# A banded recurrence beside weight quantisation: the scan's initial value from PSUM, and fewer waits per VectorE instruction

## The chip, the cores and the metric

The kernel runs on the 8 cores of one Trainium2 chip. The batch of 16 is split, two items to a core, and the cores do not talk to each other. The metric is the device time in microseconds of the slowest core.

## What is computed

Cut to what matters here (per batch item; `a` is the context, `b` the layer-normalised `x`):

```python
D = sqrt(max(aa + bb - 2 a @ b.T, 0))               # 512 x 512 distances
# dynamic time warping, row by row
r[i, j] = D[i, j] + min(r[i-1, j], r[i, j-1], r[i-1, j-1])
# walk back from (511, 511): diagonal, up or left, whichever is least
i_idx, j_idx, valid = backtrack(r)
x = x + zeros.at[j_idx].add(a[i_idx] * valid)
# feed-forward with blockwise FP4 quantise-dequantise (blocks of 16)
fp4_linear = lambda x, w: einsum('bsk,nk->bsn', fp4(x), fp4(w))
h = silu(fp4_linear(ln(x), w_gate)) * fp4_linear(ln(x), w_up)
x = x + fp4_linear(h, w_down)                        # hidden size 1408
```

## The kernel before

The kernel has four stages.

**Distances.** Both distance matrices are computed with split fp16 matmuls and stored to a table in HBM.

**Forward recurrence** (`recurrence`). The 512 columns are cut into 32 bands of 16 columns, so that 32 bands x 2 batch items lie on 64 partitions. Each band runs 4 rows (`LAG`) behind the band to its left. One step `s` therefore works on one row of every band, and there are 512 + 4 x 31 = 636 steps. A step is two VectorE instructions. Min (L543) takes the smaller of the row above and the row above shifted by one, into `u`. The scan (L549) runs along the 16 columns: state = min(state, u) + D. Column 0 of `u` and of `R` stands for the neighbouring band's last column. It gets there by a way round: after every second step TensorE multiplies the last column of two finished rows with a shift matrix (L591, into the PSUM tile `f_edge`), which moves each band's value to the partitions of the next band, and ScalarE copies the two values into column 0 of `u` (L622), adding `big_edge` for the first band. The scan has the constant BIG as its initial value.

**Backward path** (`path`). The same shape in fp16: min's place is taken by a comparison (L746, into `b_nv`), the scan (L750) marks which cells lie on the path, the edge goes by L790 and L810. A "min" in what follows is L543 or L746. There are again 636 steps.

**Feed-forward.** It quantises activations and multiplies. It begins when the path is known.

The work that sets the order in the two middle stages is written by hand. Steps are taken in chunks of 8. Behind each min, and behind each scan, there is one place for a **filler**: a piece of the weights' quantisation (class `Weights`, on 128x64 pieces: p_max, p_div, p_inv, p_a, p_scaled), or, behind the scans of steps 1, 3 and 5 of a chunk, a piece of a chunk's after-work: forward the three steps of the direction codes (`compare`: f_over L521, f_above L527, kr L532), backward the two of the counts (b_X L729, b_red L734). Not every place has a filler: there are 34 weight tiles, 4 chunks to each, and some places of a chunk stay empty. TensorE's and ScalarE's queues have their own parts of the quantisation between the edge instructions (p_turn L1075 and L1082; the relu and identity of L1048 and L1052; the evacuations of L1058 and L1065).

```python
            if q % 2 and s + 1 < ROWS:
                dve.wait_ge(placed, (s + 1) // 2)
```

Of the kernel before, what the change touches and what calls it, by code (L numbers as in the profile page):

```python
# [447 lines left out]
class Rings:  # L448
# [14 lines left out]
    def fill(self, pool, c):  # L463
# [5 lines left out]
        self.nc.gpsimd.tensor_copy(self.R[:, BODY - 1, 0:1], c["zero_edge"][0:PD, :]).then_inc(self.filled, 1)  # L469

# [11 lines left out]
def late_groups(chunk):  # L482

    return [g for g in range(CB - 1) if (S + LAG * g) // CH == chunk]

def recurrence(nc, es, block, table, rings, kr, gr, late, codes_ready, path_room, c, fill, stored):

    def sem(name):  # L490
# [6 lines left out]
    (min_done, row_done, shifted, placed, over_done, above_done, codes_done, turns_summed, turns_kept) = (  # L497
        sem(n) for n in ("min_done", "row_done", "shifted", "placed", "over_done", "above_done", "codes_done",
# [14 lines left out]
    def compare(dve, chunk, step):  # L513
# [22 lines left out]
    def _(dve):  # L536
        dve.wait_ge(d_loaded[0], 16)
        dve.wait_ge(placed, 1)
        for s in range(ROWS):
# [4 lines left out]
                                    R[:, (r - 1) % BODY, 0:CW], ALU.min).then_inc(min_done, 1)  # L544
            fill.vector(dve, chunk, 2 * q)
            if q == CH - 1 and chunk + 1 < CHUNKS_:
                dve.wait_ge(d_loaded[(chunk + 1) % NCH], (chunk + 1) // NCH * 16 + 16)
            dve.wait_ge(min_done, s + 1)
            nc.vector.tensor_tensor_scan(R[:, r, 0:1 + CW], u[:, r % (2 * CH), :], Dr[:, r, :],  # L549
                                         BIG, ALU.min, ALU.add).then_inc(row_done, 1)  # L550
            if q in CODE_ROWS and chunk:
                compare(dve, chunk - 1, CODE_ROWS.index(q))
            else:
                fill.vector(dve, chunk, 2 * q + 1)
            if q % 2 and s + 1 < ROWS:

                dve.wait_ge(placed, (s + 1) // 2)
# [15 lines left out]
    def _(pe):  # L573
# [25 lines left out]
    def _(act):  # L599
        act.sem_inc(placed, 1)  # L600

        def after(group):

            act.wait_ge(codes_done, (S + LAG * group) // CH + 1)
# [69 lines left out]
class PathRoom:  # L674
# [13 lines left out]
    def clear(self, pool, gr):  # L688
        for t, v in ((self.N[:, :, :], 0.0), (self.nv[:, :, :], 0.0), (self.red[:, :], 0.0),
                     (gr[:, 0, 0:1], 0.0), (gr[:, 0, 1:1 + CW], 1.0)):  # L690
            self.nc.gpsimd.memset(t, v).then_inc(self.cleared, 1)
# [5 lines left out]
def path(nc, es, block, kr, gr, codes_ready, room, c, out_counts, fill, early, x, ctx_in):  # L697

    def sem(name):  # L700
# [5 lines left out]
    (nv_done, row_done, shifted, placed, x_done, sum_done, cnt_ready, cnt_out) = (  # L706
        sem(n) for n in ("nv_done", "row_done", "shifted", "placed", "x_done", "sum_done", "cnt_ready", "cnt_out"))
# [9 lines left out]
    def _(dve):  # L717
        dve.wait_ge(start_ready, CLEARED)

        def counts(chunk, step):  # L720
# [5 lines left out]
            if step == 0:  # L726
                if chunk:
                    dve.wait_ge(sum_done, chunk)
                nc.vector.tensor_tensor(X[:, 0:rows, :], N[:, lo:lo + rows, 0:1 + CW], gr[:, slot:slot + rows, :],  # L729
                                        ALU.mult).then_inc(x_done, 1)  # L730
            else:
                dve.wait_ge(x_done, chunk + 1)
# [8 lines left out]
        dve.wait_ge(placed, skipped // 2)  # L741
        for done in range(skipped, SLOTS):
# [17 lines left out]
            if q % 2 and done + 1 < SLOTS:  # L760

# [905 lines left out]
```

## Time and profile before

| | us |
|---|---|
| median of 3 runs | 923.94 (922.82 to 924.34) |
| the profiled execution, its own time | 923.79 |
| its span, slowest core (cores: 920.0 to 922.1) | 922.1 |
| VectorE busy | 805.7 (87%), 4916 instructions |
| TensorE matmul busy | 571.4 (62%) |
| ScalarE busy | 378.9 (41%) |
| GpSimd busy | 93.1 (10%) |

The span is the time from the first to the last instruction that the profiler saw on a core; the execution's own time is slightly longer. Busy time counts an engine once where two of its instructions overlap. A group's line in the profile gives the line of code and the engine, the operation, the tiles as output<-inputs, their shape, the count, the busy time, the mean duration of one in ns, and the idle time ahead of it.

### The profile page before, as it was taken

The numbers are of one execution on the slowest core, as the hardware profiler recorded it, in microseconds if no ns is written. First come the engines' busy times: TensorE is split into PE (matmuls) and PEld (weight loads), VectorE is DVE, ScalarE is ACT, GpSimd is POOL, SyncE is SP. The second block draws the span as 40 slices with busy tenths as digits, with TensorE's granted clock in tenths as the row PEclk, the third lists the DMA queues.
The fourth block names the chain that finished last, engine by engine and source line by source line (L and its number), as shares of the span: only waits on it lengthen the run. The fifth ranks groups of instructions, "written<-read, shape, count | busy, mean of one in ns | idle before, by whom it ended". The sixth has DMA issues, their size and how long they took to land. (4 is left out here: it accounts for less than half of the span.)

```text
span 922.1 us, 14597 instructions; the slowest of 8 cores (920.0 to 922.1 us)
## 1 busy us (share of the span) xinstructions
PE 571.4 (62%) x3024; PEld 341.9 (37%) x3024; DVE 805.7 (87%) x4916; ACT 378.9 (41%) x1168; POOL 93.1 (10%) x108
## 2 busy tenths in 40 slices
PE   4934666666676666443434343432246979999997
PEld 2413444444444444332323232321132435445553
DVE  6869999999999999999999999888867897887894
ACT  2834454454545465644444444432311222323331
POOL 3320000000000000000000000000004363321221
PEclk9965555555555555555555555555556989999999
DMA  7372211111111112200000000000001000000000
GB/s 238 36 63 34 32 20 33 21 30 23 20 33 20 33 22 44 79 12 21 12 21 12 20 21 1 1 1 0 1 26 44 12 12 23 23 12 13 12 12 23
DMA packets 85814, 25.82 MB, mean 28 GB/s; under 512 B 76128, under 2 KB 76640, under 8 KB 85664
## 3 DMA queue, kind: packets, MB, share of 16 engines
q1 hardware_dynamic: 85728, 24.90, 13.4%
q14 instruction: 59, 0.48, 0.3%
q8 instruction: 27, 0.44, 0.2%
HBM read 19.66 MB, written 5.23 MB: 27 GB/s over the span
## 5 line engine op out<-in xcount | busy, mean ns | idle before, releaser
L591 PE MATMUL f_edge<-f_R,shift_right 64*64 64x2 f32 x636 | 117.8, 253 | 128.4 <-DVE f_R L549 127.9
L790 PE MATMUL b_edge<-b_N,shift_left 64*64 64x2 f16 x320 | 67.1, 210 | 181.9 <-DVE b_N L750 180.7
L591 PEld LDWEIGHTS f_edge<-f_R,shift_right 64*64 64x64 f32 x636 | 90.5, 201 | 180.5 <-DVE f_R L549 176.2
L810 ACT ACTIVATE b_nv<-b_edge,one_edge 64x2 f16<-64x2 f32 x320 | 84.3, 264 | 177.2 <-PE b_edge L790 177.2
L622 ACT ACTIVATE f_u<-f_edge,big_edge 64x2 f32<-64x2 f32 x318 | 82.0, 258 | 162.5 <-PE f_edge L591 162.0
L790 PEld LDWEIGHTS b_edge<-b_N,shift_left 64*64 64x64 f16 x320 | 39.7, 124 | 226.8 <-DVE b_N L750 225.3
L750 DVE TENSOR_TENSOR_SCAN b_N<-b_nv,b_N 64x17 f16<-64x17 f16 x636 | 116.0, 182 | 7.7 <-issue 0.2
L1512 PE MATMUL m_gu<-wgu,m_xT 128*128 128x512 f16 (+1 forms) x576 | 121.6, 369 | 0.7 <-ACT m_xT L1260 0.7
L746 DVE TENSOR_TENSOR b_nv<-kr,b_N 64x16 f16<-64x16 f16 x636 | 101.4, 159 | 20.4 <-DVE b_N L750 1.5
L543 DVE TENSOR_TENSOR f_u<-f_R 64x16 f32<-64x16 f32 x636 | 104.6, 164 | 15.7 <-ACTq L600 5.7
L549 DVE TENSOR_TENSOR_SCAN f_R<-f_u,f_Dr 64x17 f32<-64x17 f32 x636 | 114.2, 180 | 2.2 <-issue 0.5
L1075 PE MATMUL p_turn<-ident,p_scaled 128*128 128x128 f32 x264 | 105.0, 501 | 0.0
L1512 PEld LDWEIGHTS m_gu<-wgu,m_xT 128*128 128x128 f16 x576 | 56.7, 100 | 58.8 <-issue 4.9
L1194 POOL TENSOR_TENSOR m_pa<-columns,m_first 128x512 f32<-128x512 f32 x7 | 7.3, 1042 | 626.4 <-DVE m_path L1404 626.4
L1075 PEld LDWEIGHTS p_turn<-ident,p_scaled 128*128 128x128 f32 x264 | 66.1, 310 | 5.1 <-issue 3.3
L1546 PE MATMUL m_dn<-wd,m_hT 128*128 128x512 f16 x264 | 60.0, 387 | 0.0
L1036 DVE TENSOR_TENSOR p_scaled<-p_a,p_scale 128x64 f32<-128x64 f32 x264 | 55.0, 210 | 0.3 <-issue 0.3
L1029 DVE TENSOR_TENSOR p_a<-p_a,p_p 128x64 f32<-128x64 f32 x264 | 54.3, 206 | 0.1
L1005 DVE TENSOR_TENSOR p_a<-p_raw,p_inv 128x64 f32<-128x64 f32 x264 | 53.9, 204 | 0.0
L1023 DVE TENSOR_TENSOR p_a<-p_a,p_p 128x64 f32<-128x64 f32 x264 | 53.8, 204 | 0.0
L985 DVE TENSOR_REDUCE p_max<-p_raw 128x4 f32<-128x64 f32 x264 | 52.0, 199 | 0.3 <-issue 0.2
L1270 ACT ACTIVATE m_act<-m_gu 128x512 f32<-128x512 f32 (+1 forms) x24 | 13.5, 561 | 67.9 <-PE m_gu L1512 67.9
(179 smaller groups left out, 992.3 us busy)
## 6 DMA issues: line engine op xcount, KB each, us to landing
p_raw<-in_L_ffn_w_gate_dram SPq DMA_DIRECT2D x11, 256.0 KB, 3.7
p_raw<-in_L_ffn_w_up_dram SPq DMA_DIRECT2D x11, 256.0 KB, 4.3
f_Dr<-table SPq DMA_DIRECT2D x80, 32.0 KB, 2.5
d_xin<-in_x_dram SPq DMA_DIRECT2D x4, 512.0 KB, 8.2
table<-d_s SPq DMA_DIRECT2D x8, 256.0 KB, 6.4
m_craw<-in_ctx_dram SPq DMA_DIRECT2D x2, 1024.0 KB, 7.4
m_xin<-in_x_dram SPq DMA_DIRECT2D x8, 256.0 KB, 2.6
p_raw<-in_L_ffn_w_down_dram SPq DMA_DIRECT2D x8, 256.0 KB, 2.6
```

Of the source, the lines that this page charges most:

```text
L543: nc.vector.tensor_tensor(u[:, r % (2 * CH), 1:1 + CW], R[:, (r - 1) % BODY, 1:1 + CW], R[:, (r - 1) % BODY, 0:CW], ALU.min).then_inc(min_ ...
L549: nc.vector.tensor_tensor_scan(R[:, r, 0:1 + CW], u[:, r % (2 * CH), :], Dr[:, r, :], BIG, ALU.min, ALU.add).then_inc(row_done, 1)
L591: nc.tensor.matmul(edge[:, (s // 2) % 2, 0:2], c["shift_right"][0:PD, 0:PD], R[:, r - 1:r + 1, CW], start=True, stop=True).then_inc(shifte ...
L622: nc.scalar.activation(u[:, at:at + 2, 0], edge[:, (s // 2) % 2, 0:2], ACT.Identity, bias=c["big_edge"][0:PD, 0:1]).then_inc(placed, 1)
L746: nc.vector.tensor_tensor(nv[:, rho % (2 * CH), 1:1 + CW], kr[:, SLOTS - 1 - done, :], N[:, (rho + 1) % BODY, 0:CW], ALU.is_le).then_inc(n ...
L750: nc.vector.tensor_tensor_scan(N[:, rho, 0:1 + CW], nv[:, rho % (2 * CH), :], N[:, (rho + 1) % BODY, 0:1 + CW], 1.0, ALU.min, ALU.max).the ...
L790: nc.tensor.matmul(edge[:, (done // 2) % 2, 0:2], c["shift_left"][0:PD, 0:PD], N[:, rho:rho + 2, CW], start=True, stop=True).then_inc(shif ...
L810: nc.scalar.activation(nv[:, d0 % (2 * CH):d0 % (2 * CH) + 2, 0], edge[:, (done // 2) % 2, 0:2], ACT.Identity, bias=c["one_edge"][0:PD, 0: ...
L1036: nc.vector.tensor_tensor(blocks(self.scaled[n], i), blocks(q["a"], i), spread(q["scale"], i), ALU.mult).then_inc(self.scaled_ready[n], 1)
L1075: self.nc.tensor.matmul(self.pt[n][:, pair, :], self.scaled[n][:, pair * P:(pair + 1) * P], self.c["ident32"][:, :], start=(pair == 0), st ...
L1512: last = nc.tensor.matmul(p_gu[side][(t + i) % 2][:, 0:k * P], xT[:, t % 2, a, kk, :], wgu[:, w, kk, o:o + k * P], start=(kk == 0 and a == ...
L1546: last = nc.tensor.matmul(p_dn[:, :], hT[:, a, kk, :], wd[:, w, kk, :], start=(kk == 0 and a == 0 and w == 0), stop=(kk == FT - 1 and a == 1))
```

## The change

Five things are done:

- The scans take the neighbour's edge as their initial value directly from the PSUM tile `edge`, a [64, 1] operand, in place of a constant. ScalarE's copies (L622, L810) go. Column 0 of `u` is always BIG and that of `nv` always 1, and `Dr`'s column 0 is filled with `big_edge` once, which keeps the first band apart.
- The wait for `shifted` stands ahead of the filler between an even step's min and its scan, or, where there is no filler, ahead of the scan.
- The wait for the next chunk of D moves from the last scan of a chunk to the min behind it.
- Waits of VectorE on its own earlier instructions are left out where another instruction lies between: in `compare`, in `counts`, and in `Weights.vector`.
- ScalarE's and TensorE's waits for the two `hi` and `low` halves are for both at once. The late groups' wait goes with their last row.

```diff
@@ Rings.fill
+        first = c["big_edge"][0:PD, :].rearrange("p (r o) -> p r o", o=1).to_broadcast([PD, BODY, 1])
+        self.nc.gpsimd.tensor_copy(self.Dr[:, :, 0:1], first).then_inc(self.filled, 1)
@@ compare
         if step == 0:
-            dve.wait_ge(codes_done, chunk)
-            nc.vector.tensor_tensor(over[:, 0:rows, ::-1], left, u[:, u0:u0 + rows, 1:1 + CW],
-                                    ALU.is_ge).then_inc(over_done, 1)
+            if chunk == CHUNKS_ - 1:
+                dve.wait_ge(codes_done, chunk)
+            nc.vector.tensor_tensor(over[:, 0:rows, ::-1], left, u[:, u0:u0 + rows, 1:1 + CW], ALU.is_ge)
...
-            dve.wait_ge(over_done, chunk + 1)
-            dve.wait_ge(above_done, chunk + 1)
+            if chunk >= CHUNKS_ - 2:
+                dve.wait_ge(above_done, chunk + 1)
@@ recurrence, vector
+            e = s - LAG
+            if e >= 0 and e % 2 == 0:
+                dve.wait_ge(shifted, e // 2 + 1)
             fill.vector(dve, chunk, 2 * q)
-            if q == CH - 1 and chunk + 1 < CHUNKS_:
-                dve.wait_ge(d_loaded[(chunk + 1) % NCH], (chunk + 1) // NCH * 16 + 16)
             dve.wait_ge(min_done, s + 1)
             nc.vector.tensor_tensor_scan(R[:, r, 0:1 + CW], u[:, r % (2 * CH), :], Dr[:, r, :],
-                                         BIG, ALU.min, ALU.add).then_inc(row_done, 1)
+                                         edge[:, e // 2 % 2, e % 2:e % 2 + 1] if e >= 0 else BIG,
+                                         ALU.min, ALU.add).then_inc(row_done, 1)
             if q in CODE_ROWS and chunk:
                 compare(dve, chunk - 1, CODE_ROWS.index(q))
             else:
+                if q == CH - 1 and chunk + 1 < CHUNKS_:
+                    dve.wait_ge(d_loaded[(chunk + 1) % NCH], (chunk + 1) // NCH * 16 + 16)
                 fill.vector(dve, chunk, 2 * q + 1)
-            if q % 2 and s + 1 < ROWS:
-
-                dve.wait_ge(placed, (s + 1) // 2)
@@ recurrence, tensor
                     pe.wait_ge(row_done, s + 1)
-                    pe.wait_ge(placed, s // 2)
@@ recurrence, scalar
-                s = chunk * CH + 2 * pair + 1
-                if s < ROWS:
-                    act.wait_ge(shifted, s // 2 + 1)
-                    at = (s - 1 + LAG) % (2 * CH)
-                    nc.scalar.activation(u[:, at:at + 2, 0], edge[:, (s // 2) % 2, 0:2], ACT.Identity,
-                                         bias=c["big_edge"][0:PD, 0:1]).then_inc(placed, 1)
@@ path, vector
+            e = done - LAG
+            if e % 2 == 0:
+                dve.wait_ge(shifted, e // 2 + 1)
             fill.vector(dve, CHUNKS_ + chunk, 2 * q)
             dve.wait_ge(nv_done, done + 1)
             nc.vector.tensor_tensor_scan(N[:, rho, 0:1 + CW], nv[:, rho % (2 * CH), :],
-                                         N[:, (rho + 1) % BODY, 0:1 + CW], 1.0,
+                                         N[:, (rho + 1) % BODY, 0:1 + CW],
+                                         edge[:, e // 2 % 2, 1 - e % 2:2 - e % 2] if done > skipped else
+                                         c["one_edge"][0:PD, :],
                                          ALU.min, ALU.max).then_inc(row_done, 1)
...
-            if q % 2 and done + 1 < SLOTS:
-
-                dve.wait_ge(placed, (done + 1) // 2)
@@ Weights.vector
                 nc.vector.tensor_reduce(q["max"][:, at], blocks(self.raw[n], slot), AX.X, ALU.max,
-                                        apply_absolute_value=True).then_inc(self.largest[n], 1)
+                                        apply_absolute_value=True)
...
             if slot < pieces:
-                dve.wait_ge(self.inverse[n], 2 * g + 2)
...
                 elif slot < 12 and i < 2 * pieces:
                     i -= pieces
                     at = slice(i * PIECE, (i + 1) * PIECE)
-                    dve.wait_ge(self.added[n], before + i + 1)
-                    nc.vector.tensor_tensor(q["a"][:, at], q["a"][:, at], q["p"][:, at],
-                                            ALU.subtract).then_inc(self.rounded[n], 1)
+                    nc.vector.tensor_tensor(q["a"][:, at], q["a"][:, at], q["p"][:, at], ALU.subtract)
                 elif slot < 12 and i < 3 * pieces:
                     i -= 2 * pieces
-                    dve.wait_ge(self.rounded[n], before + i + 1)
-                    if g:
+                    if g and i == 0:
                         dve.wait_ge(self.turned[n], before // 2)
```

No VectorE instruction of the two recurrences changes its place; the waits on them do. VectorE in the middle of the forward recurrence, before (scans are printed as SCALAR_TENSOR_TENSOR; p_a and p_p are fillers):

```order
L549 SCALAR_TENSOR_TENSOR f_R<-f_u,f_Dr 64x17 [waits f_min_done]
L527 TENSOR_TENSOR f_above<-f_R 64x8x16
L543 TENSOR_TENSOR f_u<-f_R 64x16 [waits f_row_done,f_placed]
L1005 TENSOR_TENSOR p_a<-p_raw,p_inv 128x64 [waits p_inverse0]
...
L543 TENSOR_TENSOR f_u<-f_R 64x16 [waits f_row_done]
L1011 TENSOR_SCALAR p_p<-p_a 128x128 [waits p_normal0]
L549 SCALAR_TENSOR_TENSOR f_R<-f_u,f_Dr 64x17 [waits f_min_done]
L532 TENSOR_TENSOR kr<-f_over,f_above 64x128 [waits f_above_done,f_over_done]
L543 TENSOR_TENSOR f_u<-f_R 64x16 [waits f_row_done,f_placed]
```

The same place after the change:

```order
L551 SCALAR_TENSOR_TENSOR f_R<-f_u,f_edge,f_Dr 64x17 [waits f_min_done]
L529 TENSOR_TENSOR f_above<-f_R 64x8x16
L544 TENSOR_TENSOR f_u<-f_R 64x16 [waits f_row_done]
L982 TENSOR_TENSOR p_a<-p_raw,p_inv 128x64 [waits f_shifted]
...
L544 TENSOR_TENSOR f_u<-f_R 64x16 [waits f_row_done]
L987 TENSOR_SCALAR p_p<-p_a 128x128
L551 SCALAR_TENSOR_TENSOR f_R<-f_u,f_edge,f_Dr 64x17 [waits f_min_done]
L534 TENSOR_TENSOR kr<-f_over,f_above 64x128
L544 TENSOR_TENSOR f_u<-f_R 64x16 [waits f_row_done]
```

The second wait of every other min is gone, a wait for the matmul stands with the filler behind it, and the scan reads `f_edge`.

VectorE near the end of the backward path, where the places hold no filler, before:

```order
L746 TENSOR_TENSOR b_nv<-kr,b_N 64x16 [waits b_row_done,b_placed]
L750 SCALAR_TENSOR_TENSOR b_N<-b_nv,b_N 64x17 [waits b_nv_done]
L746 TENSOR_TENSOR b_nv<-kr,b_N 64x16 [waits b_row_done]
L750 SCALAR_TENSOR_TENSOR b_N<-b_nv,b_N 64x17 [waits b_nv_done]
L729 TENSOR_TENSOR b_X<-b_N,gr 64x136 [waits b_sum_done]
```

And after:

```order
L744 SCALAR_TENSOR_TENSOR b_N<-b_nv,b_edge,b_N 64x17 [waits b_nv_done,b_shifted]
L737 TENSOR_TENSOR b_nv<-kr,b_N 64x16 [waits b_row_done]
L744 SCALAR_TENSOR_TENSOR b_N<-b_nv,b_edge,b_N 64x17 [waits b_nv_done]
L720 TENSOR_TENSOR b_X<-b_N,gr 64x136
L737 TENSOR_TENSOR b_nv<-kr,b_N 64x16 [waits b_row_done]
```

Here the second wait has moved from every other min to every other scan.

## Rows read from the trace of the kernel before

**Rows 1.** The page's head.

```profile
span 922.1 us, 14597 instructions; the slowest of 8 cores (920.0 to 922.1 us)
```

**Rows 2.** Busy time by stretch: microseconds, then each engine's busy time and instructions.

```profile
60.00:380.00 320.00, 198.77 (x976) 138.83 (x977) 303.17 (x2453) 162.59 (x581) 1.52 (x5) 0.50 0.21 33
380.00:681.00 301.00, 120.08 (x501) 73.78 (x502) 272.46 (x2097) 123.58 (x448) 0.00 (x0) 0.50 0.04 10
681.00:922.10 241.10, 215.68 (x1377) 110.04 (x1374) 186.31 (x287) 61.90 (x81) 72.29 (x50) 0.92 0.06 20
```

**Rows 3.** Groups by line: the scans and mins (busy us, mean ns | idle before).

```profile
L750 DVE TENSOR_TENSOR_SCAN b_N<-b_nv,b_N 64x17 f16<-64x17 f16 x636 | 116.0, 182 | 7.7 <-issue 0.2
...
L549 DVE TENSOR_TENSOR_SCAN f_R<-f_u,f_Dr 64x17 f32<-64x17 f32 x636 | 114.2, 180 | 2.2 <-issue 0.5
...
L543 DVE TENSOR_TENSOR f_u<-f_R 64x16 f32<-64x16 f32 x636 | 104.6, 164 | 15.7 <-ACTq L600 5.7 <-issue 0.5 <-DVE f_R L549 0.3
L746 DVE TENSOR_TENSOR b_nv<-kr,b_N 64x16 f16<-64x16 f16 x636 | 101.4, 159 | 20.4 <-DVE b_N L750 1.5 <-issue 1.1
```

**Rows 4.** VectorE in order of time, forward: start us, length us, instruction.

```profile
250.88 0.20 DVE L1036 TENSOR_TENSOR p_scaled<-p_a,p_scale 128x64 f32<-128x64 f32 x1
251.00 0.16 DVE L543 TENSOR_TENSOR f_u<-f_R 64x16 f32<-64x16 f32 x1
...
251.32 0.19 DVE L532 TENSOR_TENSOR kr<-f_over,f_above 64x128 f16<-64x128 f16 x1
251.50 0.17 DVE L543 TENSOR_TENSOR f_u<-f_R 64x16 f32<-64x16 f32 x1
```

**Rows 5.** VectorE in order of time, backward: behind b_X, and without fillers.

```profile
561.20 0.20 DVE L729 TENSOR_TENSOR b_X<-b_N,gr 64x136 f16<-64x136 f16 x1
561.38 0.16 DVE L746 TENSOR_TENSOR b_nv<-kr,b_N 64x16 f16<-64x16 f16 x1
...
662.82 0.19 DVE L750 TENSOR_TENSOR_SCAN b_N<-b_nv,b_N 64x17 f16<-64x17 f16 x1
663.04 0.16 DVE L746 TENSOR_TENSOR b_nv<-kr,b_N 64x16 f16<-64x16 f16 x1
663.24 0.19 DVE L750 TENSOR_TENSOR_SCAN b_N<-b_nv,b_N 64x17 f16<-64x17 f16 x1
663.53 0.16 DVE L746 TENSOR_TENSOR b_nv<-kr,b_N 64x16 f16<-64x16 f16 x1
```

**Rows 6.** All engines in order of time, around one late copy of the edge.

```profile
257.06 0.80 PE L1075 MATMUL p_turn<-ident,p_scaled 128*128 128x128 f32 x2
257.07 0.27 DVE L521 TENSOR_TENSOR f_over<-f_R,f_u 64x128 f16<-64x128 f32 x1
257.17 0.26 ACT L622 ACTIVATE f_u<-f_edge,big_edge 64x2 f32<-64x2 f32 x1 [1.04 <-PE f_edge L591]
...
257.46 0.17 DVE L543 TENSOR_TENSOR f_u<-f_R 64x16 f32<-64x16 f32 x1
```

**Rows 7.** Single lines, durations min/median/max ns: VectorE with constants and with pointers.

```profile
L1400 DVE TENSOR_SCALAR m_pa<-columns,m_first x4: 281/283/286, 688.9 to 689.5; 128x128 f32<-128x128 f32 x4
...
L1011 DVE TENSOR_SCALAR p_p<-p_a x132: 194/211/216, 69.4 to 581.7; 128x128 uint32<-128x128 uint32 x132
...
L1404 DVE SCALAR_TENSOR_TENSOR m_path<-columns,m_last,m_pa x4: 348/348/350, 689.7 to 690.5; 128x128 f16<-128x128 f32 x4
...
L668 DVE TENSOR_TENSOR m_cparts<-m_craw,m_cparts x16: 258/260/276, 672.0 to 680.0; 128x128 f16<-128x128 f32 x16
...
L257 DVE SCALAR_TENSOR_TENSOR d_s<-d_er,d_s x8: 691/692/693, 32.2 to 56.8; 128x512 f32<-128x512 f32 x8
...
L214 DVE TENSOR_SCALAR d_z<-d_xin,d_mv,d_m2r x8: 527/544/846, 11.6 to 25.2; 128x512 f32<-128x512 f32 x8
...
L872 DVE TENSOR_SCALAR m_qx_p<-m_qx_p x9: 294/419/427, 701.3 to 862.6; 128x512 f32<-128x512 f32 x7, 128x256 f32<-128x256 f32 x2
```

**Rows 8.** Single lines: VectorE with one input from PSUM, and with none.

```profile
L230 DVE TENSOR_TENSOR d_zT<-d_pz,d_zT x8: 681/682/693, 14.5 to 30.5; 128x512 f16<-128x512 f32 x8
...
L255 DVE TENSOR_TENSOR d_er<-d_er,d_rs x8: 670/679/692, 31.5 to 56.1; 128x512 f32<-128x512 f32 x8
```

More of the change, by code:

```diff
@@ L482, in late_groups @@
 def late_groups(chunk):
-    return [g for g in range(CB - 1) if (S + LAG * g) // CH == chunk]
+    return [g for g in range(CB - 1) if (S + LAG * g + LAG - 1) // CH == chunk]
 def recurrence(nc, es, block, table, rings, kr, gr, late, codes_ready, path_room, c, fill, stored):
@@ L496, in recurrence @@
     turns = es.enter_context(nc.psum_tensor("f_turns", [PD, CH, 1 + CW], F32))
-    (min_done, row_done, shifted, placed, over_done, above_done, codes_done, turns_summed, turns_kept) = (
-        sem(n) for n in ("min_done", "row_done", "shifted", "placed", "over_done", "above_done", "codes_done",
+    (min_done, row_done, shifted, above_done, codes_done, turns_summed, turns_kept) = (
+        sem(n) for n in ("min_done", "row_done", "shifted", "above_done", "codes_done",
                          "turns_summed", "turns_kept"))
@@ L599, in _ @@
     def _(act):
-        act.sem_inc(placed, 1)
         def after(group):
-            act.wait_ge(codes_done, (S + LAG * group) // CH + 1)
+            act.wait_ge(codes_done, (S + LAG * group + LAG - 1) // CH + 1)
             codes = kr[:, S + LAG * group:S + LAG * (group + 1), :]
@@ L688, in clear @@
     def clear(self, pool, gr):
-        for t, v in ((self.N[:, :, :], 0.0), (self.nv[:, :, :], 0.0), (self.red[:, :], 0.0),
+        for t, v in ((self.N[:, :, :], 0.0), (self.nv[:, :, :], 1.0), (self.red[:, :], 0.0),
                      (gr[:, 0, 0:1], 0.0), (gr[:, 0, 1:1 + CW], 1.0)):
@@ L705, in path @@
     cnt = es.enter_context(nc.psum_tensor("b_cnt", [P, 2, NT, B], F32))
-    (nv_done, row_done, shifted, placed, x_done, sum_done, cnt_ready, cnt_out) = (
-        sem(n) for n in ("nv_done", "row_done", "shifted", "placed", "x_done", "sum_done", "cnt_ready", "cnt_out"))
+    (nv_done, row_done, shifted, x_done, sum_done, cnt_ready, cnt_out) = (
+        sem(n) for n in ("nv_done", "row_done", "shifted", "x_done", "sum_done", "cnt_ready", "cnt_out"))
     skipped = SLOTS - ROWS
@@ L731, in counts @@
             else:
-                dve.wait_ge(x_done, chunk + 1)
+                if chunk == CHUNKS_ - 1:
+                    dve.wait_ge(x_done, CHUNKS_)
                 with nc.allow_low_precision(reason="whole numbers up to 2048"):
@@ L788, in _ @@
                 pe.wait_ge(row_done, done + 1)
-                pe.wait_ge(placed, done // 2)
                 nc.tensor.matmul(edge[:, (done // 2) % 2, 0:2], c["shift_left"][0:PD, 0:PD],
@@ L803, in _ @@
             act.sem_inc(counted, skipped)
-        act.sem_inc(placed, 1)
-        def place(done):
-            act.wait_ge(shifted, done // 2 + 1)
-            d0 = (BODY - 1 - done - LAG) % BODY
-            nc.scalar.activation(nv[:, d0 % (2 * CH):d0 % (2 * CH) + 2, 0], edge[:, (done // 2) % 2, 0:2], ACT.Identity,
-                                 bias=c["one_edge"][0:PD, 0:1]).then_inc(placed, 1)
         for chunk in range(CHUNKS_):
             for pair in range(CH // 2):
-                place(chunk * CH + 2 * pair + 1)
                 fill.scalar(act, CHUNKS_ + chunk, pair)
@@ L917, in __init__ @@
         self.raw = [sb(f"raw{n}", [P, D]) for n in range(2)]
-        (self.loaded, self.largest, self.divisor, self.scale_ready, self.inverse, self.normal, self.masked,
-         self.raised, self.added, self.rounded, self.scaled_ready, self.turned, self.hi, self.low,
+        (self.loaded, self.normal, self.masked, self.raised, self.scaled_ready, self.turned, self.hi, self.low,
          self.kept) = (sem(n) for n in (
-             "loaded", "largest", "divisor", "scale", "inverse", "normal", "masked", "raised", "added", "rounded",
-             "scaled", "turned", "hi", "low", "kept"))
+             "loaded", "normal", "masked", "raised", "scaled", "turned", "hi", "low", "kept"))
     def room(self, es, wgu, wd):
@@ L985, in vector @@
                 nc.vector.tensor_reduce(q["max"][:, at], blocks(self.raw[n], slot), AX.X, ALU.max,
-                                        apply_absolute_value=True).then_inc(self.largest[n], 1)
+                                        apply_absolute_value=True)
             elif slot == 9:
-                dve.wait_ge(self.largest[n], before + pieces)
                 nc.vector.tensor_scalar(q["div"][:, 0:nb], q["max"][:, 0:nb], (1 + 2.0 ** -23) / 6.0, 1e-12,
-                                        ALU.mult, ALU.max).then_inc(self.divisor[n], 1)
+                                        ALU.mult, ALU.max)
             elif slot == 10:
                 nc.vector.tensor_scalar(q["scale"][:, 0:nb], q["max"][:, 0:nb], WS / 6.0, WS * 1e-12,
-                                        ALU.mult, ALU.max).then_inc(self.scale_ready[n], 1)
+                                        ALU.mult, ALU.max)
             elif slot > 10:
                 half = slice((slot - 11) * nb // 2, (slot - 10) * nb // 2)
-                dve.wait_ge(self.divisor[n], g + 1)
-                nc.vector.reciprocal(q["inv"][:, half], q["div"][:, half]).then_inc(self.inverse[n], 1)
+                nc.vector.reciprocal(q["inv"][:, half], q["div"][:, half])
         now = self.unit(chunk, 1)
@@ L1009, in vector @@
                 at = slice(i * P, (i + 1) * P)
-                dve.wait_ge(self.normal[n], before + 2 * i + 2)
                 nc.vector.tensor_scalar(q["p"][:, at].bitcast(U32), q["a"][:, at].bitcast(U32), 0x7F800000, None,
@@ L1021, in vector @@
                     at = slice(i * PIECE, (i + 1) * PIECE)
-                    dve.wait_ge(self.raised[n], g * 4 + 4)
-                    nc.vector.tensor_tensor(q["a"][:, at], q["a"][:, at], q["p"][:, at],
-                                            ALU.add).then_inc(self.added[n], 1)
+                    if i == 0:
+                        dve.wait_ge(self.raised[n], g * 4 + 4)
+                    nc.vector.tensor_tensor(q["a"][:, at], q["a"][:, at], q["p"][:, at], ALU.add)
                 elif slot < 12 and i < 2 * pieces:
```

9 lines of the change are left out of this document (2 added, 7 removed).

## The prediction

> **What bounds the kernel now.** I read the page's head, then the busy time of three stretches, then the groups by line, and last the order of time. The profiled execution spans 922.1 us [rows 1]; its own time is 923.8 us and the median of the runs is 923.9 us, so 1.7 us lie around the span and the sum below can be held against the median as it stands. The stretches [rows 2] show VectorE busy 303 of 320 us in the forward recurrence and 272 of 301 us in the backward one, with TensorE at 199 and 120 us and ScalarE at 163 and 124 us. Only the last 241 us, the feed-forward part, have another shape, and the change does not touch it. So VectorE's stream of small instructions is the bound of 620 us.
>
> In that stream two lines alternate, min (L543, or L746 backward) and scan (L549, L750), 636 times in each direction [rows 3], and each waits for the one before. The time order [rows 4, 5] gives the rules by which I cost everything; rows 4 and 5 are one example of each, and the counts come from the order of the instructions.
> - Work that waits for nothing late starts 0.08 us before its predecessor's printed end (a 0.20 us filler at 250.88, min at 251.00). An instruction therefore takes its printed time less 0.08 from the engine.
> - Without a filler, min starts 0.03 us after the scan's end if it has one wait (scan 662.82, 0.19 long, min 663.04), and the scan follows min by 0.20.
> - With two waits, min starts 0.10 us after the scan's end (scan 663.24, min 663.53): 0.29 in place of 0.22. The second wait is an instruction of its own, here the one that really waits, and what follows comes 0.07 later.
>
> **The change part by part.**
>
> *The scan's initial value becomes a pointer, one value per partition, read from PSUM.* That is 632 forward scans (the first four keep the constant) and 636 backward. No scan of before has a pointer, so the cost is bounded by others [rows 7]. TENSOR_SCALAR at 128x128: 211 ns with constants (L1011), 283 with one pointer (L1400), so 72. Two inputs at 128x128: 260 ns without (L668), 348 with a pointer (L1404), so 88, of which the second operation takes 13 (L257, 692 ns with it, against L255, 679), so 75. TENSOR_SCALAR at 128x512: 419 with constants (L872), 544 with two pointers (L214), so 62 each. The four L1400 start from 688.9 to 689.5, 0.20 apart at 0.28 of length: the overlap is still 0.08, so the added time is taken from the engine and not hidden behind the neighbour. I take 75 ns, nearest to the form with two input streams. Does PSUM as source add to it? The same operation at 128x512 takes 682 ns with one stream from PSUM (L230) and 679 from SBUF (L255) [rows 8]: nothing. But no row has a pointer there. So the bounds are 0 (if the scan fetches its initial value this way whatever it is, or the fetch passes while it waits) and 125 ns, L214's price of two fetches, if one from PSUM takes as long as two. The pointer lengthens both the chain and the engine time, whether a filler stands there or not, so nothing covers it: 1,268 x 0.075 = **+95.1 us**.
>
> The Trainium skill, Perfetto Trace Analysis, section Optimizing Scalar/DVE Operations, gives VectorE about 60 ns of access overhead on SBUF and 125 on PSUM. If the pointer paid that difference of 65 ns as well, the estimate for it would be 140 ns and the first term +177.5, the whole 1,081 us. Rows 8 speak against it, for streams.
>
> *Waits leave min.* Forward: after kr (78 times) min no longer has two waits: now 0.18 after kr's start (251.32 to 251.50), then 0.12, kr being 0.19 long: 78 x 0.06 = -4.7. After f_over and f_above (260 ns each) the engine is busy for 0.18 anyway, so the second wait there is free and its removal is too. In the 59 places with no filler, min takes over the wait for the next D chunk from the scan and stays at two. The 77 scans that give it up gain some 0.02 (a filler stands before them and covers most): -1.5. Backward: 142 mins without a filler x 0.07 = -9.9; 77 behind b_X, 0.18 after its start (561.20 to 561.38), where its own 0.20 less 0.08 would allow 0.125, x 0.055 = -4.2; behind b_red -1. **-21.3 us.**
>
> *The wait for the matmul must stand somewhere.* It goes before the even row's filler, where one wait in place of none is free (fillers with one wait and with none stand equally close). Where there is no filler, the scan has two waits, and min_done, the late one, is again the separate instruction: 104 x 0.07 backward, 6 more than before forward: **+7.7 us.**
>
> *Waits between the fillers go* (largest, divisor, added, rounded). They stand before an instruction whose turn has not yet come. Nothing, -0.6 at the reciprocals.
>
> *ScalarE's 638 copies of the edge go* (L622, L810). They are on no full engine, but min waits for them through "placed". Where TensorE is at a p_turn, the copy is late: 257.17 to 257.43, and min, free to go by 257.26, starts at 257.46 [rows 6], 0.20 lost. L543 sat idle 15.7 us [rows 3]; 5.7 of it is the start and 6.4 are the 62 double waits, so 3.6 are such stalls, and more hides under the tail of the instruction ahead. I estimate 5 forward and 1 backward. After the change the scan of row s+3 waits for the matmul alone, one 0.26 us copy less, and later in the row: the stalls go, **-6 us**. What is late next is that matmul; it has over a row to spare, more if the rows lengthen.
>
> Sum: 95.1 - 21.3 + 7.7 - 0.6 - 6 = +74.9, so 923.8 + 74.9 = 998.7, said as **999 us**. A measurement of this kernel can tell about 0.2% (2 us) from no change.
>
> The rule that speaks against the wait terms is in the Trainium skill, VectorE: DVE Perf Modes, section The DRAIN you can't avoid: between VectorE instructions a semaphore costs nothing extra, so count operations and not semaphores. Rows 5 disagree where a second wait stands in a dependent chain: 0.29 against 0.22.
>
> **The rivals.**
> - *The pointer is free* (chance 0.13). If the scan reads an initial value in the same way from a constant or from memory, or the fetch passes while it waits for min, only the rest is left: 923.8 - 20.2 = 904 us. For it: no row has a scan with a pointer. Against it: the scan at 64x17 is only 16 and 23 ns longer than the min at 64x16 [rows 3], so no fetch is in it now, and three forms agree on the price [rows 7]. It decides on each scan, and the sign turns at 20.2 / 1,268 = 16 ns.
> - *Part of it is hidden* (0.13): 16 to 55 ns, 924 to 973 us; at 40 ns, 954 us. For it: a dependent instruction stands waiting, and the fetch may start before. Against: the last three L1400 waited for nothing and the first for the instruction ahead, and all paid the same, 281 to 286 ns.
> - *A pointer into PSUM costs much more* (0.12): above 95 and up to 125 ns, 1,024 to 1,062 us. For it: it is fetched from another memory, and no row shows one. Against: rows 8.
> - *The wait instructions cost nothing and their removal gives nothing* (0.04): then the terms -21.3, +7.7 and -0.6 go, and 923.8 + 95.1 - 6 = 1,013 us. Against: the 0.07 in rows 5.
>
> **How the numbers follow.** The forecast, 55 to 95 ns for the pointer and the waits as summed (973 to 1,024 us), has 0.58. The range runs from 958 us (43 ns) to 1,062 us (125 ns, the upper bound): it leaves out the free pointer and the lower half of the partly hidden one, 2 in 10. Faster by over 0.2%: the free pointer, 0.13. Within 0.2%: 0.02 of the partly hidden. Slower: 0.58 + 0.12 + 0.04 + 0.11 = 0.85.
>
> **What would show it.** Right: both scans at a mean of about 255 ns in place of 180 and 182; min and filler lengths unchanged; min 0.03 after the scan's end in all backward rows without a filler; scans there 0.27 behind min every second row; forward stretch near 345 us, backward near 335 us; ScalarE down by 166 us of work without effect; the feed-forward part still 241 us. Wrong: scans at 180 ns (then 904 us), or at 320 ns (then over 1,070), or scans of the right length with gaps ahead of them because the matmul is late.

## The result and the profile after

The changed kernel takes 974.7 us (median, 972.7 to 977.5) against 924.1 us of the kernel before: a ratio of 1.055, with a 95% interval of 1.052 to 1.059. It is slower by 51 us. I had predicted 999 us, in a range of 958 to 1,062.

The page of the profile after, its head and the two scans among the groups by line (busy us, mean ns | idle before, in us); they answer to [rows 1] and [rows 3]:

```profile
span 975.7 us, 12520 instructions; the slowest of 8 cores (967.8 to 975.7 us)
...
L744 DVE TENSOR_TENSOR_SCAN b_N<-b_nv,b_edge,b_N 64x17 f16<-64x17 f16 x635 | 156.3, 246 | 14.9
...
L551 DVE TENSOR_TENSOR_SCAN f_R<-f_u,f_edge,f_Dr 64x17 f32<-64x17 f32 x632 | 151.7, 240 | 1.8
```

The scans went from 180 and 182 ns to 240 and 246. There are 2,077 instructions fewer: 638 copies of ScalarE, and the rest are wait instructions, 801 of them VectorE's. In spite of that the two recurrences grew.

How long they are is read best from the line of min, which gives its first and last start. The same view of the kernel before and of the one after, forward and backward (durations min/median/max in ns, then the starts in us); before:

```profile
L543 DVE TENSOR_TENSOR f_u<-f_R x636: 158/164/172, 63.2 to 376.7; 64x16 f32<-64x16 f32 x159
...
L746 DVE TENSOR_TENSOR b_nv<-kr,b_N x636: 151/159/166, 380.6 to 679.6; 64x16 f16<-64x16 f16 x159
```

And after:

```profile
L544 DVE TENSOR_TENSOR f_u<-f_R x636: 129/158/171, 61.1 to 396.4; 64x16 f32<-64x16 f32 x159
...
L737 DVE TENSOR_TENSOR b_nv<-kr,b_N x636: 123/157/166, 399.5 to 726.9; 64x16 f16<-64x16 f16 x159
```

Forward 313.5 us before and 335.3 after, +21.8; backward 299.0 and 327.4, +28.4. These two make 50.2 us, nearly the whole difference of the medians (50.6). I use these lengths in all that follows, since on the eight cores of one trace they agree within 0.5 us. (The expectations count from the first start to the last scan's end, 0.4 to 0.5 us more.) In many executions two or more cores spend some 22 us more in the feed-forward part, whatever the kernel, at a lower granted clock (in e1's, 264 us on core 5 and 242 on core 7), so whole times are only compared on one chip.

The span of the profiled execution grew by more, 53.6 us, and that rest is not the change. Core 4, the slowest, spends 248.8 us behind the last min, and core 0 of the same execution 242.2. Core 0 and then core 4, busy times of the same stretch; the granted clock, third from the end, is 0.93 and 0.90:

```profile
727.00:976.00 249.00, 214.72 (x1401) 110.48 (x1401) 187.23 (x292) 61.90 (x81) 72.29 (x50) 0.93 0.06 20
```

```profile
727.00:976.00 249.00, 222.19 (x1401) 112.98 (x1401) 187.40 (x292) 62.04 (x81) 72.35 (x50) 0.90 0.06 20
```

VectorE of the changed kernel in order of time, forward:

```profile
268.14 0.24 DVE L551 TENSOR_TENSOR_SCAN f_R<-f_u,f_edge,f_Dr 64x17 f32<-64x17 f32 x1
268.31 0.20 DVE L982 TENSOR_TENSOR p_a<-p_raw,p_inv 128x64 f32<-128x64 f32 x1
268.43 0.16 DVE L544 TENSOR_TENSOR f_u<-f_R 64x16 f32<-64x16 f32 x1
268.52 0.21 DVE L982 TENSOR_TENSOR p_a<-p_raw,p_inv 128x64 f32<-128x64 f32 x1
268.65 0.24 DVE L551 TENSOR_TENSOR_SCAN f_R<-f_u,f_edge,f_Dr 64x17 f32<-64x17 f32 x1
```

The filler starts 0.17 us behind the scan's start; before, a filler followed by 0.10 on the mean. The overlap at the scan's end is still 0.07 to 0.08, so the engine pays for the pointer even where nothing depends on the scan at once. Backward, without fillers:

```profile
700.30 0.25 DVE L744 TENSOR_TENSOR_SCAN b_N<-b_nv,b_edge,b_N 64x17 f16<-64x17 f16 x1
700.59 0.16 DVE L737 TENSOR_TENSOR b_nv<-kr,b_N 64x16 f16<-64x16 f16 x1
700.85 0.25 DVE L744 TENSOR_TENSOR_SCAN b_N<-b_nv,b_edge,b_N 64x17 f16<-64x17 f16 x1
701.14 0.16 DVE L737 TENSOR_TENSOR b_nv<-kr,b_N 64x16 f16<-64x16 f16 x1
701.34 0.25 DVE L744 TENSOR_TENSOR_SCAN b_N<-b_nv,b_edge,b_N 64x17 f16<-64x17 f16 x1
```

Every min now starts 0.04 after its scan's end (700.30 + 0.25 to 700.59). Scans follow min by 0.20 or, every second time, by 0.26: the second wait, moved from min to scan. What grew is the scan itself, 0.25 in place of 0.19.

### The profile page after: what moved, and what is told of

It reads as the page before. It is cut to its first block and busy times, and to the rows that moved or that the text cites. A ratio compares the mean times of both kernels' runs of the same rounds, so it can differ in the third digit from the quotient of the medians.

```text
span 975.7 us, 12520 instructions; the slowest of 8 cores (967.8 to 975.7 us)
## 1 busy us (share of the span) xinstructions
PE 579.3 (59%) x3024; PEld 343.9 (35%) x3024; DVE 865.1 (89%) x4916; ACT 233.0 (24%) x530; POOL 93.3 (10%) x109
## 5 line engine op out<-in xcount | busy, mean ns | idle before, releaser
L744 DVE TENSOR_TENSOR_SCAN b_N<-b_nv,b_edge,b_N 64x17 f16<-64x17 f16 x635 | 156.3, 246 | 14.9
L551 DVE TENSOR_TENSOR_SCAN f_R<-f_u,f_edge,f_Dr 64x17 f32<-64x17 f32 x632 | 151.7, 240 | 1.8
L1485 PE MATMUL m_gu<-wgu,m_xT 128*128 128x512 f16 (+1 forms) x576 | 126.5, 380 | 0.7 <-ACT m_xT L1233 0.7
L544 DVE TENSOR_TENSOR f_u<-f_R 64x16 f32<-64x16 f32 x636 | 101.1, 159 | 10.9 <-PEq L161 4.4
L737 DVE TENSOR_TENSOR b_nv<-kr,b_N 64x16 f16<-64x16 f16 x636 | 98.7, 155 | 8.3
L612 ACT ACTIVATE gr<-f_turns,one 64x136 f16<-64x136 f32 x80 | 29.8, 372 | 228.1 <-PE f_turns L584 228.1
L1009 DVE TENSOR_TENSOR p_scaled<-p_a,p_scale 128x64 f32<-128x64 f32 x264 | 52.8, 201 | 0.0
L1366 DVE SCALAR_TENSOR_TENSOR m_h<-m_gu,m_act 128x512 f32<-128x512 f32 (+1 forms) x24 | 15.4, 643 | 24.9 <-ACT m_act L1243 24.6
L1519 PEld LDWEIGHTS m_dn<-wd,m_hT 128*128 128x128 f16 x264 | 26.2, 101 | 31.8 <-issue 7.3
```

Of the source, the lines that this page charges most:

```text
L544: nc.vector.tensor_tensor(u[:, r % (2 * CH), 1:1 + CW], R[:, (r - 1) % BODY, 1:1 + CW], R[:, (r - 1) % BODY, 0:CW], ALU.min).then_inc(min_ ...
L737: nc.vector.tensor_tensor(nv[:, rho % (2 * CH), 1:1 + CW], kr[:, SLOTS - 1 - done, :], N[:, (rho + 1) % BODY, 0:CW], ALU.is_le).then_inc(n ...
L1485: last = nc.tensor.matmul(p_gu[side][(t + i) % 2][:, 0:k * P], xT[:, t % 2, a, kk, :], wgu[:, w, kk, o:o + k * P], start=(kk == 0 and a == ...
L1519: last = nc.tensor.matmul(p_dn[:, :], hT[:, a, kk, :], wd[:, w, kk, :], start=(kk == 0 and a == 0 and w == 0), stop=(kk == FT - 1 and a == 1))
```

## The experiments

Two theories stood against each other. **P**: the pointer's fetch is paid on each scan, whatever memory it is in; the removed waits give back some 20 to 30 us. ("Fetch" stands for what a pointer adds to the scan; the runs show its price and not how it comes about.) **W**: a good part of the loss is in the new wait for the matmul or in the source in PSUM, next to TensorE's writes. Later a second question came up: what in two waits costs 0.07 us.

### e1: the constant again

```diff
-                                         edge[:, e // 2 % 2, e % 2:e % 2 + 1] if e >= 0 else BIG,
+                                         BIG,
```

(and 1.0 in the backward scan). The neighbour's edge is left out of the recurrence, here and in e2; every instruction is still there. 

> The changed kernel with the scans' initial value a constant again (BIG forward, 1.0 backward); the matmuls of the edge and the waits for them stay. The neighbour band's edge is left out of the recurrence, so the bands are computed apart. Theory P (the pointer is the price: some 0.061 us forward and 0.064 us backward on each of 1,268 scans): scans back to 180 and 182 ns, forward stretch 335.8 - 38.6 = 297 us, backward 328.0 - 40.6 = 287 us, the whole 895 us. Theory W (the wait for the matmul, or the way it is placed, is a part of the price): scans at 180 ns but stretches above 305 and 295 us, since the gaps ahead of them stay; the whole above 910 us.

Measured, the two mins' lines and the scans' groups:

```profile
L544 DVE TENSOR_TENSOR f_u<-f_R x636: 131/160/171, 62.1 to 358.4; 64x16 f32<-64x16 f32 x159
...
L737 DVE TENSOR_TENSOR b_nv<-kr,b_N x636: 125/158/167, 361.4 to 647.8; 64x16 f16<-64x16 f16 x159
...
L744 DVE TENSOR_TENSOR_SCAN b_N<-b_nv,b_N 64x17 f16<-64x17 f16 x636 | 115.8, 182 | 14.6
L551 DVE TENSOR_TENSOR_SCAN f_R<-f_u,f_Dr 64x17 f32<-64x17 f32 x636 | 112.2, 176 | 1.8
```

296.3 and 286.4 us, where P said 297 and 287; the scans take 176 and 182 ns. Against the changed kernel this is 39.0 us over 632 scans and 41.0 over 636: **62 and 64 ns for each pointer, 80.0 us in all**. W falls: the wait for the matmul is still in e1, and the loss is gone. The price of one pointer is in fact a little higher forward. By the tally of neighbours explained further below, the instruction behind a scan starts 65 ns later in the changed kernel than in e1, forward and backward alike. Forward 1.9 us of it is given back ahead of the fillers (min to filler 90 ns on the mean in e1, 86 in the changed kernel, at 600 places): in e1's shorter rows the matmul seems to come late now and then. In whole time e1 is 0.966 of the kernel before on the same chip (0.963 to 0.969), 913.5 against 945.4 us. The 895 of the expectation was counted from 924, another chip's.

### e2: the pointer into SBUF

```diff
-                                         edge[:, e // 2 % 2, e % 2:e % 2 + 1] if e >= 0 else BIG,
+                                         c["big_edge"][0:PD, :],
```

> The changed kernel with the scans' initial value read by a pointer from constant tiles in SBUF (big_edge, one_edge) in place of the matmul's tile in PSUM; matmuls and waits stay, the neighbour's edge is left out of the recurrence. Theory P (the fetch itself costs, whatever the memory): scans at 240 and 246 ns as in the changed kernel, the whole within 2 us of 974. Theory M (the source in PSUM, beside TensorE's writes, is what costs): scans at 200 ns or less, the whole below 930 us. If the two memories differ the other way, SBUF at the 72 to 75 ns that the pointer forms of the kernel before showed: scans at 253 and 256 ns, the whole about 988 us.

```profile
L544 DVE TENSOR_TENSOR f_u<-f_R x636: 130/161/171, 62.0 to 394.7; 64x16 f32<-64x16 f32 x159
...
L737 DVE TENSOR_TENSOR b_nv<-kr,b_N x636: 125/158/167, 397.8 to 722.4; 64x16 f16<-64x16 f16 x159
...
L744 DVE TENSOR_TENSOR_SCAN b_N<-b_nv,one_edge,b_N 64x17 f16<-64x17 f16 x636 | 154.4, 243 | 14.9
L551 DVE TENSOR_TENSOR_SCAN f_R<-f_u,big_edge,f_Dr 64x17 f32<-64x17 f32 x636 | 151.9, 239 | 1.8
```

332.7 and 324.6 us, so 36.4 and 38.2 us above e1, over 636 scans each: 57 and 60 ns, and 60 in both directions from the scan's start to the next. So nearly all of the price is there without PSUM, which adds 4 to 5 ns. M falls, and so does my 75 ns: even from SBUF a pointer in the scan costs less than in L1400 and L1404 [rows 7], and about the 62 that L214 had given. In whole time e2 is 1.045 of the kernel before on the same chip (1.039 to 1.050).

### e3: the waits without the pointer

The changed kernel's waits, with ScalarE's copies kept and the constant initial value:

```diff
             e = s - LAG
             if e >= 0 and e % 2 == 0:
-                dve.wait_ge(shifted, e // 2 + 1)
+                dve.wait_ge(placed, e // 2 + 1)
             fill.vector(dve, chunk, 2 * q)
             dve.wait_ge(min_done, s + 1)
...
-                                         edge[:, e // 2 % 2, e % 2:e % 2 + 1] if e >= 0 else BIG,
+                                         BIG,
```

> The changed kernel's waits with the old way of the edge: ScalarE copies it into column 0, the scan's initial value is a constant, and the wait for that copy stands where the changed kernel waits for the matmul. Theory P with my sum of the waits: 924 - 20 = 904 us, and up to 3 us less if the waits were worth more than I summed (the changed kernel came out 8 us better on that side than summed). Min at 164 and 159 ns as before if ScalarE's writes are what made it longer, at 159 and 155 as in the changed kernel if not; no stalls behind f_over, since the copy's wait is later. The rival, that a semaphore costs nothing between VectorE instructions and all that the waits gave came from ScalarE being out of the loop: 918 to 924 us.

```profile
L542 DVE TENSOR_TENSOR f_u<-f_R x636: 130/160/172, 61.8 to 363.9; 64x16 f32<-64x16 f32 x159
...
L741 DVE TENSOR_TENSOR b_nv<-kr,b_N x636: 125/157/167, 367.3 to 653.9; 64x16 f16<-64x16 f16 x159
```

302.1 and 286.6 us: 11.4 and 12.4 less than before, 23.8 in all, where 20 to 23 was expected. In whole time it is 0.974 of the kernel before on the same chip (0.972 to 0.976), faster by 2.6%. So waits cost, and most of what they give is there without the change's first half. Beside e1, which has the same waits and no copy in the loop, it lacks 5.8 us forward and 0.2 backward: that is what taking ScalarE out is worth. Min takes 161 and 156 ns on the mean, against 164 and 159 before, so it is not ScalarE's writes that made it longer.

### e4: only the order of two waits

The trace has 1,140 wait instructions of VectorE in either kernel; before min they now hold the wait for `placed` where they held the one for `row_done`:

```diff
             dve.wait_ge(row_done, s)
+            if s and s % 2 == 0:
+                dve.wait_ge(placed, s // 2)
             nc.vector.tensor_tensor(u[:, r % (2 * CH), 1:1 + CW], R[:, (r - 1) % BODY, 1:1 + CW],
...
-            if q % 2 and s + 1 < ROWS:
-
-                dve.wait_ge(placed, (s + 1) // 2)
```

(the same backward). 

> The kernel before, with nothing changed but the order of two waits ahead of every other min: row_done is written first and placed behind it, so that the separate instruction waits for placed (done long ago) and min itself for row_done. Theory S (what costs is the late wait standing in an instruction of its own): min starts 0.03 us after the scan's end everywhere; 142 x 0.07 + 77 x 0.055 + 1 backward and 78 x 0.06 + 62 x 0.07 forward, 24 us less: 900 us. The rival (two waits cost 0.07 whatever their order): within 2 us of 924.

```profile
L545 DVE TENSOR_TENSOR f_u<-f_R x636: 132/161/171, 62.4 to 368.3; 64x16 f32<-64x16 f32 x159
...
L747 DVE TENSOR_TENSOR b_nv<-kr,b_N x636: 125/158/166, 372.2 to 653.2; 64x16 f16<-64x16 f16 x159
```

305.9 and 281.0 us: 7.6 and 18.0 less, 25.6 where S said 24. That the sum came so near is partly luck: its parts were 9 forward and 15 backward. Forward, 2.4 us are lost again behind f_over, where min now starts 263 ns after it in place of 233, since ScalarE's copies come late there. Whole time 0.971 (0.967 to 0.975). The order of time backward, where every second min still has two waits:

```profile
641.21 0.19 DVE L751 TENSOR_TENSOR_SCAN b_N<-b_nv,b_N 64x17 f16<-64x17 f16 x1
641.43 0.17 DVE L747 TENSOR_TENSOR b_nv<-kr,b_N 64x16 f16<-64x16 f16 x1
641.63 0.19 DVE L751 TENSOR_TENSOR_SCAN b_N<-b_nv,b_N 64x17 f16<-64x17 f16 x1
641.86 0.16 DVE L747 TENSOR_TENSOR b_nv<-kr,b_N 64x16 f16<-64x16 f16 x1
642.05 0.19 DVE L751 TENSOR_TENSOR_SCAN b_N<-b_nv,b_N 64x17 f16<-64x17 f16 x1
```

From scan to min 0.22 and 0.23 each time; before, every second one was 0.29 [rows 5]. So here a second wait is free if it is the separate instruction and its semaphore has long been raised, and it costs 0.07 us if the late one is separate. Backward this alone gives more than all the removed waits of e3 (12.4), since e3 still has 104 scans with the costly order.

### e5: e3 with the late wait in the instruction itself

```diff
             fill.vector(dve, chunk, 2 * q)
             dve.wait_ge(min_done, s + 1)
+            if edge_due and not filled:
+                dve.wait_ge(placed, e // 2 + 1)
```

and the wait for D's next chunk behind `row_done` instead of ahead of it. 

> As the run e3_waits_only (ScalarE's copies, constant initial values, the changed kernel's waits), and wherever min or scan still has two waits, the late one (row_done or min_done) is written first, so that the separate instruction waits for what has long been there (D's load, the copy). Theory S, with the 0.07 us of the late wait: forward 302.6 - (59 + 8) x 0.07 = 297.9 us, backward 287.2 - 104 x 0.07 = 279.9 us, both together 35 us below the kernel before, a ratio near 0.962. The rival (two waits cost the same whatever their order): as e3, a ratio of 0.974.

```profile
L544 DVE TENSOR_TENSOR f_u<-f_R x636: 131/160/171, 62.9 to 360.0; 64x16 f32<-64x16 f32 x159
...
L745 DVE TENSOR_TENSOR b_nv<-kr,b_N x636: 125/158/166, 363.4 to 642.5; 64x16 f16<-64x16 f16 x159
```

297.1 and 279.1 us: 5.0 and 7.5 less than e3 (4.7 and 7.3 expected), and 36.3 less than the kernel before. Its two fastest executions took 886.9 and 887.2 us, those of the kernel before on that chip 924.6 and 924.7. This version beats both kernels; e6 below equals it.

### e6: the copy's wait always with the scan

```diff
-            if edge_due and filled:
-                dve.wait_ge(placed, e // 2 + 1)
             fill.vector(dve, chunk, 2 * q)
             dve.wait_ge(min_done, s + 1)
-            if edge_due and not filled:
+            if edge_due:
                 dve.wait_ge(placed, e // 2 + 1)
```

> As e5, but the wait for the copy always stands with the scan, as its separate instruction, and never ahead of the filler. In e3 the gap between min and the filler behind it was 10 ns longer on the mean than with no copy in the loop (5.9 us in all, forward). Theory L (a late copy holds up the filler, and the scan needs the edge only some 0.1 us later): forward below 297 us, by 3 to 5 us less than e5; backward as e5 within 0.5 us. The rival: the separate instruction ahead of each second scan costs more than the stalls it avoids, forward 1 us or more above e5.

```profile
L544 DVE TENSOR_TENSOR f_u<-f_R x636: 131/160/172, 62.7 to 359.6; 64x16 f32<-64x16 f32 x159
...
L745 DVE TENSOR_TENSOR b_nv<-kr,b_N x636: 125/158/166, 362.9 to 642.5; 64x16 f16<-64x16 f16 x159
```

296.9 and 279.6 us: 0.2 less forward, 0.5 more backward. Theory L fails: the late copy no longer holds the filler, it holds the scan instead, as the scans' group says:

```profile
L555 DVE TENSOR_TENSOR_SCAN f_R<-f_u,f_Dr 64x17 f32<-64x17 f32 x636 | 112.4, 177 | 5.2 <-ACT f_u L623 3.4
```

The scans now stand idle for 5.2 us, and 3.4 of it end with ScalarE's copy. From min to filler the mean falls from 99 to 86 ns, and from filler to scan it grows from 135 to 146. In e5 the same group has:

```profile
L555 DVE TENSOR_TENSOR_SCAN f_R<-f_u,f_Dr 64x17 f32<-64x17 f32 x636 | 112.2, 176 | 1.2
```

The rival, forward 1 us or more above e5, fails too. In whole time e6 is 0.960 of the kernel before on the same chip (0.956 to 0.964), from two executions of each.

### e7: the changed kernel with the late wait in the instruction itself

The same turn of the order as in e5, with the pointer kept. 

> The changed kernel itself, with its pointer into PSUM, and the order of two waits turned as in e5. Theory S: scans at 240 and 246 ns as before the turn, forward 335.8 - 4.7 = 331.1 us, backward 328.0 - 7.3 = 320.7 us: 12 us off the changed kernel, and still 30 us or more slower than the kernel before. If the pointer fetch has hidden the separate wait already: no change in either stretch.

```profile
L546 DVE TENSOR_TENSOR f_u<-f_R x636: 130/160/171, 61.7 to 391.9; 64x16 f32<-64x16 f32 x159
...
L741 DVE TENSOR_TENSOR b_nv<-kr,b_N x636: 123/157/166, 394.9 to 715.0; 64x16 f16<-64x16 f16 x159
```

330.2 and 320.1 us: 5.1 and 7.3 less than the changed kernel, and 37.8 more than the kernel before. Order and pointer add up without touching each other. Beside e5, which has the same waits, the pointer costs 33.1 and 41.0 us. Backward that is e1's value again. Forward 33.1 is less than 39.0, since e5 has late copies and e7 has none: from min to filler e5 takes 99 ns on the mean and e7 86, 7.9 us in all, and from the scan to what follows it the pointer again costs 65 ns.

### e8: only the waits between the fillers

The kernel before with the changed kernel's class `Weights`, so without the waits for largest, divisor, inverse, normal, added and rounded. ScalarE's and TensorE's waits for the two halves at once come with it. 

> The kernel before, with the class Weights of the changed kernel and nothing else: the waits of a filler on an earlier filler go. In the sum I gave them 0.6 us. The comparison of the gaps says more: between filler and scan 141 ns on the mean before and 135 after, forward, 3.5 us, of which the moved wait for D is a part. Theory F (a wait instruction ahead of a filler holds up the scan behind it at times): forward 311 to 312 us, backward 297 to 298 us. The rival (those waits are free, and the 3.5 us are all the wait for D): within 0.5 us of 313.9 and 299.4.

```profile
L543 DVE TENSOR_TENSOR f_u<-f_R x636: 156/164/172, 62.2 to 374.9; 64x16 f32<-64x16 f32 x159
...
L746 DVE TENSOR_TENSOR b_nv<-kr,b_N x636: 151/159/166, 378.8 to 676.6; 64x16 f16<-64x16 f16 x159
```

312.7 and 297.8 us: 0.8 and 1.2 less, 2.0 in all. That is more than my 0.6, less than theory F wanted and more than its rival allowed. Forward 1.1 us stand between min and filler. Backward 1.1 stand between scan and min in the second row of a chunk, where there is no filler, so it is not shown that the fillers' waits gave them. These waits are nearly free: at most 2.0 us.

## Why sign and range held, and where the terms were off

The sign, the mechanism and the place were as predicted: the pointer's price, paid on all 1,268 scans, against waits that give back a part. The forecast's own band (973 to 1,024 us) holds 974.7, at its edge. Two terms were mis-sized, in the same direction, and explain the 24 us between 999 and 974.7. "Min lengths unchanged" and "ScalarE down by 166 us", among the signs of being right, did not hold.

**The pointer: +95.1 predicted, 80.0 measured** (e1). I took 75 ns, from the form with two input streams (L1404) and from L1400; measured are 62 and 64 ns with PSUM as source, 65 from the scan to what follows it. L214, the 128x512 form, had given 62, and I had not taken it. That PSUM adds next to nothing was right: 4 to 5 ns. The Trainium skill, Perfetto Trace Analysis, section Optimizing Scalar/DVE Operations, has VectorE's access overhead at about 60 ns on SBUF and 125 on PSUM. A pointer does not pay this difference of 65 (e2 against e1 and the changed kernel). Its whole price here is 57 to 65 ns.

**Everything else: -20.2 predicted, -29.8 measured** (e1 against before: 17.2 forward, 12.6 backward). The trace's instructions, tallied by pair of neighbours in the kernel before and in e1 (mean ns from start to start; worked out from the two traces), show where:

```
pair                          count   before   e1    us saved   summed as
forward   kr -> min              78      182   119      4.9      4.7
          f_over -> min          79      233   185      3.8      } 5 as
          f_above -> min         78      212   186      2.0      } stalls
          filler -> scan        600      141   135      3.5      1.5
          scan -> filler        330      103   100      0.9      0
          scan -> min            70      284   271      0.9      0
          filler -> min         330      121   118      0.8      0.6
          min -> filler         600       90    90      0.5      0
backward  scan -> min           238      266   221     10.9      9.9
          b_X -> min             77      182   127      4.3      4.2
          min -> scan           218      195   226     -6.6     -7.3
          min -> filler         418       83    79      1.5      0
          b_red -> min           77      202   187      1.2      1
          filler -> min         243      127   123      1.0      0
```

- The waits on min behind kr and b_X, and where nothing stands between, came out as summed, within 1 us each. So did the moved wait (-6.6 for -7.3).
- The stalls behind f_over and f_above: 5.8 for the 5 that I estimated. The second wait has no share in them: e4, which turns the order and keeps the copies, has 263 and 217 ns there.
- The wait for D's next chunk was worth twice what I summed. Of the 3.5 us at filler -> scan, 3.2 stand at the 77 scans that gave it up, 0.041 us each (183 ns before, 142 in e1) where I had 0.02, and the other 523 hardly move (135 and 134). So the filler ahead of the scan does not cover the late wait in the separate instruction. In e8, which keeps this wait, the 77 have 183. One of them before, 0.17 from filler to scan, and the same place in e1, 0.13:

```profile
228.23 0.21 DVE L1011 TENSOR_SCALAR p_p<-p_a 128x128 uint32<-128x128 uint32 x1
228.40 0.18 DVE L549 TENSOR_TENSOR_SCAN f_R<-f_u,f_Dr 64x17 f32<-64x17 f32 x1
```

```profile
218.39 0.21 DVE L986 TENSOR_SCALAR p_p<-p_a 128x128 uint32<-128x128 uint32 x1
218.52 0.18 DVE L551 TENSOR_TENSOR_SCAN f_R<-f_u,f_Dr 64x17 f32<-64x17 f32 x1
```

- At nothing I had priced the 20 fillers behind a chunk's last scan: 1.0 us at scan -> filler (110 to 58 ns) and 0.7 at filler -> min (179 to 146).
- The 2.5 us at backward min -> filler and filler -> min belong to the late wait in the separate instruction too: e4, which only turns the order, has 80 and 123 ns there, and e8, which drops the fillers' waits, 83 and 126. Min itself gets shorter with it, 159 to 156 ns. What then is left of the 9.6 us is spread over many places at 1 us or less each, and which wait each belongs to was not tried.
- ScalarE's 638 copies: estimated at 6 us as stalls. e3 against e1 shows 6.0 for taking them out. That the two agree is luck, since they are not the same thing: in e3 the stalls behind f_over are gone too (its wait stands later) and others come, ahead of the filler (min -> filler 100 ns on the mean, 90 in e1).

The rivals: the free pointer, the partly hidden one (16 to 55 ns) and the dear one are out by e1 and e2. That waits cost nothing is out by e3 and e4. The rule of the Trainium skill, VectorE: DVE Perf Modes, section The DRAIN you can't avoid, that a semaphore costs nothing extra between VectorE instructions, agrees here within 2.0 us (e8) for waits between fillers, and for a second one whose semaphore is already up. It does not hold for a chain in which the late wait stands in the instruction of its own. e4 is 25.6 us of that.

In the profile after, the forecast looked for the backward and forward stretches at about 335 and 345 us; they are 327 and 335. The scans were looked for at 255 ns and are at 240 and 246. Min went from 164 and 159 ns to 159 and 155. ScalarE's busy time fell from 378.9 to 233.0 us, by 146: of the 166.3 that the copies had taken, 35 lay over its other instructions, and busy time counts an overlap once. Min stands 0.04 behind the scan's end where 0.03 was written, and the scans 0.26 behind min every second row where 0.27 was. The feed-forward part takes 242 us on core 0 (727.0 to its end), where 241 was written.

## What to carry to other kernels

Before a constant operand becomes one read from memory, look for any instruction of the same engine with a [P, 1] operand and compare it with its like without: the difference is paid per instruction, here 57 to 65 ns on one of 180, and it is the whole case in a chain of a thousand short ones. If an instruction needs two waits, put the one that comes last into the instruction itself and the early one into the separate instruction: that alone took 2.9% off this kernel. And of a change with two halves, run each alone: here one half gained 24 us, the other lost 74 on top of it (the changed kernel against e3).

## What was not expected of the hardware

- The order of two waits (e4): 0.22 against 0.29 us from scan to min, with the same two semaphores.
- A pointer costs the engine as much time as it adds to the printed length, 60 ns from SBUF and 65 from PSUM: the overlap with the next instruction stays at 0.07 to 0.08 us.
- Its price differs by form: 60 ns in the scan at 64x17 (e2), 62 each in L214, 72 in L1400, 75 in L1404 [rows 7]. Why was not tried.
